# Softmax row sums on TensorE over eight key chunks instead of four, in six of the eight attention stages

### Which function is being tuned?

```python
x = x + attn_a(layernorm(x));  x = x + ffn(layernorm(x))
x = x + attn_b(layernorm(x));  x = x + ffn(layernorm(x))
...
scores = jnp.einsum('bihd,bjhd->bhij', q, k) / scale
attn = jax.nn.softmax(scores, axis=-1)        # exp, divided by its sum over j
out = jnp.einsum('bhij,bjhd->bihd', attn, v)
```

### Which lines change?

In stages 1 to 3 and 5 to 7 VectorE adds two results of four chunks once more, in every fourth batch (b % 4 == 3), and the pair of sum matmuls is issued once for eight chunks. It comes at the sixth batch of a run for its first half, and at the second batch of the next run for its second half; where the next run begins a new stage, it comes at that run's first batch, as before. The reciprocal on ScalarE and the multiplication on VectorE move one batch later with it. The buffer that a pair of chunks is added into, and the semaphore counts waited for, follow from that. Stages 0 and 4 keep sums over two chunks. The diff:

```diff
--- before.py
+++ after.py
@@ -769,15 +769,27 @@
 
             return b // 64 % 4 > 0
 
+        def adds(b):
+
+            return (0, 1, 0, 2)[b % 4]
+
+        def eighth(b):
+
+            return (b // 4 % 2) * 1024
+
+        def late(b):
+
+            return b % 64 and quads(b - 1)
+
         n_ps = []
         n_sum = []
         for b in range(512):
             n = n_ps[-1] if b else 0
-            if b and quads(b - 1) and b % 2 == 0:
-                n += 1
+            if b and quads(b - 1):
+                n += adds(b - 1)
             n_ps.append(n + 1)
             n = n_sum[-1] if b else 0
-            n_sum.append(n + (0 if quads(b) and b % 2 else 1))
+            n_sum.append(n + (0 if quads(b) and b % 4 < 3 else 1))
 
         def by_dve(p):
 
@@ -937,19 +949,20 @@
             r = RUN_OF[b]
             p, b0, b1, _ = RUNS[r]
             if quads(b):
-                pe.wait_ge(s_ps, n_ps[b + 1] + 1)
-                so = (b // 2 % 2) * 1024
+                pe.wait_ge(s_ps, n_ps[b] + 2)
+                so = eighth(b)
             else:
                 pe.wait_ge(s_ps, n_ps[b])
                 so = (b % 4) * 1024
-            if b == b0 and 0 < r <= 16:
+            first = b == (b0 + 3 if quads(b) else b0)
+            if first and 0 < r <= 16:
                 pe.wait_ge(s_sc, r)
-            elif b == b0 and r:
+            elif first and r:
                 wait_recip(pe, p - 1, False)
             for h in range(2):
                 mm = pe.matmul(SUMB[64 * h:64 * h + 64, :], ones_b[:, 0:64],
-                               PS[:, so + h * 512:so + h * 512 + 512], start=(b == b0),
-                               stop=(b == (b1 - 1 if quads(b) else b1)),
+                               PS[:, so + h * 512:so + h * 512 + 512], start=first,
+                               stop=(b == b1),
                                tile_position=(0, 64 * h))
             mm.then_inc(s_sum, 1)
 
@@ -969,9 +982,9 @@
             pe_values(pe, b, 0)
             pe_values(pe, b, 1)
             j = b - RUNS[RUN_OF[b]][1]
-            if j == 0 and b % 256:
-                pe_sums(pe, b - 2 if quads(b - 1) else b - 1)
-            elif quads(b) and j in (2, 4, 6):
+            if j == 0 and b % 256 and not late(b):
+                pe_sums(pe, b - 1)
+            elif j == 1 and late(b - 1) or quads(b) and j == 5:
                 pe_sums(pe, b - 2)
             elif not quads(b) and j == 3:
                 for i in (3, 2, 1):
@@ -979,7 +992,7 @@
             elif not quads(b) and j > 3:
                 pe_sums(pe, b - 1)
             if last:
-                pe_sums(pe, b - 1)
+                pe_sums(pe, b)
 
         def pe_block(pe, cols, out, lhs, rhs, start, stop):
 
@@ -1318,7 +1331,8 @@
                         act_exp(act, batch + 1, 0)
                         act_exp(act, batch + 1, 1)
                     r = RUN_OF[batch]
-                    if batch == RUNS[r][1] and r > 16 and batch != 256 and not by_dve(
+                    wait = 1 if late(RUNS[r][1]) else 0
+                    if batch == RUNS[r][1] + wait and r > 16 and batch != 256 and not by_dve(
                             RUNS[r][0] - 1):
                         act_recip(act, RUNS[r][0] - 1)
                     if batch == RUNS[r][1] + 1 and 9 <= r <= 16:
@@ -1417,23 +1431,37 @@
             if not quads(b):
                 so = (b % 4) * 1024
                 if b >= 4:
-                    dve.wait_ge(s_sum, n_sum[b - 4])
+                    dve.wait_ge(s_sum, n_sum[255 if b == 257 else b - 4])
+                if b == 256:
+                    dve.wait_ge(s_ps, n_ps[b] - 1)
             elif b % 2:
                 so = 2048
                 dve.wait_ge(s_ps, n_ps[b] - 1)
                 if b % 64 == 1:
                     dve.wait_ge(s_sum, n_sum[b - 3])
+            elif b % 4 == 2:
+                so = 1024 - eighth(b)
+                dve.wait_ge(s_sum, n_sum[b - 3])
             else:
-                so = (b // 2 % 2) * 1024
-                dve.wait_ge(s_sum, n_sum[b - 4])
+                so = eighth(b)
+                if quads(b - 1):
+                    dve.wait_ge(s_ps, n_ps[b] - 1)
+                    dve.wait_ge(s_sum, n_sum[b - 5])
+                else:
+                    dve.wait_ge(s_sum, n_sum[b - 4])
             pb = ((2 * b) % 6) * 1024
             dve.tensor_add(PS[:, so:so + 1024], PR[:, pb:pb + 1024],
                            PR[:, pb + 1024:pb + 2048]).then_inc(s_ps, 1)
             if quads(b) and b % 2:
-                qo = (b // 2 % 2) * 1024
+                qo = eighth(b) if b % 4 == 1 else 1024 - eighth(b)
                 dve.wait_ge(s_ps, n_ps[b])
                 dve.tensor_add(PS[:, qo:qo + 1024], PS[:, qo:qo + 1024],
                                PS[:, 2048:3072]).then_inc(s_ps, 1)
+            if quads(b) and b % 4 == 3:
+                eo = eighth(b)
+                dve.wait_ge(s_ps, n_ps[b] + 1)
+                dve.tensor_add(PS[:, eo:eo + 1024], PS[:, eo:eo + 1024],
+                               PS[:, 1024 - eo:2048 - eo]).then_inc(s_ps, 1)
 
         def dve_out_copy(dve, r):
             c, _, b1, _ = RUNS[r]
@@ -1668,13 +1696,15 @@
                     dve_normed(dve, p - 1)
                 if j == 2 and 9 <= r <= 16:
                     dve_normed(dve, r - 9)
+                if j == 2 and later and late(b0):
+                    dve_normed(dve, p - 1)
                 for ev in events:
                     dve_event(dve, ev, batch)
                 if j == 0 and 1 <= r <= 16:
                     dve_take_sums(dve, r - 1)
                 if j == 0 and later and by_dve(p - 1):
                     dve_recip(dve, p - 1, 0)
-                if j == 1 and later and not by_dve(p - 1):
+                if j == 1 and later and not by_dve(p - 1) and not late(b0):
                     dve_normed(dve, p - 1)
```

### What does the profiler show before the change?

How to read it: one execution, slowest core, us unless ns; L and a number is a source line. 1 busy time by engine, 2 the same in 40 slices (tenths; PEclk the granted TensorE clock), 3 DMA queues, 4 the chain that set the end, 5 groups by cost and what they waited for, 6 DMA issues and landing times.

```text
span 2296.1 us, 44489 instructions; the slowest of 8 cores (2276.9 to 2296.1 us)
## 1 busy us (share of the span) xinstructions
PE 2043.3 (89%) x14385; PEld 853.1 (37%) x14450; DVE 1125.2 (49%) x1687; ACT 1496.4 (65%) x1617; POOL 103.2 (4%) x170
## 2 busy tenths in 40 slices
PE   4676789998899989998899799889998999999899
PEld 2222224443344434443344233334443444344344
DVE  4566764346635474445202477663455345634401
ACT  3667787886576766773321488778887887788230
POOL 3100000000000000000100001000000000000000
PEclk8687889999999998999999899989999999999999
DMA  9747445542443243333666422213333333333455
GB/s 209 115 90 124 120 115 123 131 112 94 128 117 120 90 134 97 114 113 113 214 194 198 139 70 81 82 53 107 105 110 109 106 109 102 115 104 93 124 142 151
DMA packets 124489, 273.86 MB, mean 119 GB/s; under 512 B 14704, under 2 KB 27120, under 8 KB 121584
## 3 DMA queue, kind: packets, MB, share of 16 engines
q1 hardware_dynamic: 108240, 184.64, 27.5%
q0 software_dynamic: 12768, 80.10, 14.5%
q10 hardware_dynamic: 3264, 6.29, 0.8%
HBM read 266.12 MB, written 58.20 MB: 141 GB/s over the span
## 4 chain that ended last, share of the span: by engine, by line
PE 68%; DVE 10%; ACT 10%; issue 9%; DMA 2%; DVEq 0%; ACTq 0%; SPq 0%; POOL 0%; POOLq 0%
PE F L989 28%; PE F L987 15%; PE S L878 9%; PE OUTB L928 9%; ACT PR L1245 7%; PE SUMB L950 2%; DVE TMP L1377 2%; DVE PS L1430 2%; PE F L815 1%; DVE XT L1486 1%; PE F L813 1%; DMA q_d<-STG 1%; DMA XT<-xT 1%; DMA W<-wb 1%; DVE HN L1381 1%
## 5 line engine op out<-in xcount | busy, mean ns | idle before, releaser
L1245 ACT ACTIVATE PR<-S,ebias 128x1024 bf16<-128x1024 f32 x1024 | 1084.5, 1110 | 363.8 <-PE S L880 334.9
L1430 DVE TENSOR_TENSOR PS<-PR 128x1024 bf16<-128x1024 bf16 x512 | 351.1, 687 | 288.8 <-ACT PR L1245 286.9
L878 PE MATMUL S<-QR,KR 64*128 64x512 bf16 x1024 | 358.2, 397 | 69.7 <-ACT PR L1245 64.3
L989 PE MATMUL F<-HN,W 128*64 128x512 bf16 x3072 | 373.9, 396 | 24.4 <-DVE HN L1381 16.7
L880 PE MATMUL S<-QR,KR 64*128 64x512 bf16 x1024 | 360.9, 400 | 0.0
L989 PE MATMUL F<-H,W 128*64 128x512 bf16 x2838 | 340.0, 381 | 0.0
L928 PE MATMUL OUTB<-PR,VR 128*64 128x512 bf16 x2048 | 331.7, 405 | 5.0 <-DVE RSTD L1362 2.7
L989 PEld LDWEIGHTS F<-HN,W 128*64 128x64 bf16 x3072 | 188.7, 114 | 190.8 <-issue 42.3
L1486 DVE SCALAR_TENSOR_TENSOR XT<-F,bcols,XT 128x512 f32<-128x512 f32 x96 | 72.0, 750 | 315.0 <-PE F L987 233.9
L989 PEld LDWEIGHTS F<-H,W 128*64 128x64 bf16 x2838 | 163.1, 110 | 145.0 <-issue 0.8
L878 PEld LDWEIGHTS S<-QR,KR 64*128 64x128 bf16 x1024 | 75.8, 94 | 366.4 <-issue 361.9
(11 more groups left out here) (184 smaller groups left out, 1607.5 us busy)
## 6 DMA issues: line engine op xcount, KB each, us to landing
W<-wb SPq DMA_DIRECT2D x640, 256.0 KB, 2.7
wb<-wall POOLq DMA_DIRECT2D x24, 1024.0 KB, 10.3
QR<-q_d SPq DMA_DIRECT2D x64, 128.0 KB, 2.6
XT<-xT POOLq DMA_DIRECT2D x4, 2048.0 KB, 13.3
x_d<-XT POOLq DMA_DIRECT2D x4, 2048.0 KB, 8.5
XT<-x_d POOLq DMA_DIRECT2D x4, 2048.0 KB, 9.6
yT<-XT POOLq DMA_DIRECT2D x24, 256.0 KB, 2.9
q_d<-STG SPq DMA_DIRECT2D x28, 128.0 KB, 8.3
```

Of the source, the lines that this page charges most:

```text
L878: pe.matmul(S[:, o:o + 512], KR[0:64, ko:ko + 128], q[0:64, :], start=True, stop=True, tile_position=(0, 0))
L989: mm = pe.matmul(out[64 * h:64 * h + 64, :], lhs[:, 64 * h:64 * h + 64], rhs, start=start, stop=stop, tile_position=(0, 64 * h))
L1245: act.activation(PR[:, pb:pb + 1024], S[:, c * 1024:c * 1024 + 1024], AF.Exp, bias=ebias[:, eb:eb + 1], scale=0.125).then_inc(s_exp, 1)
L1430: dve.tensor_add(PS[:, so:so + 1024], PR[:, pb:pb + 1024], PR[:, pb + 1024:pb + 2048]).then_inc(s_ps, 1)
```

### How fast was the old version?

| | us |
|---|---|
| time, median of 3 runs | 2346.19 (2292.33 to 2394.52) |
| time of the profiled execution | 2297.84 |
| its span on the slowest core (core 4) | 2296.1 |
| spans of all cores in it | 2276.9 to 2296.1 |
| TensorE busy | 2043.3 (89%) |
| ScalarE busy | 1496.4 (65%) |
| VectorE busy | 1125.2 (49%) |

### Faster or slower?

New time over old: 1.0052, so slower.

| | before | after |
|---|---|---|
| time, median of 14 runs each, us | 2296.74 | 2306.18 |
| ratio, 95% interval | 1 | 1.0052 (1.0036 to 1.0067) |
| profiled execution, time / span, us | 2297.84 / 2296.1 | 2305.67 / 2304.6 |

The change makes the kernel slower by 0.5%, some 12 us; by the 2% mark it is the same. Two of the three runs that the forecast started from lay 2 to 4% above the third, as runs do in which one die is at a lower granted clock whatever the kernel; ratios, and medians named further down, leave such runs out, and the time before is 2297 us rather than 2346.

What follows compares the result with a forecast made beforehand. TensorE was taken to bound the kernel where the change acts. 21 us gained less 7 us given back leaves 14 us (0.6%), from the median of 2346.19 us to 2332 us, range 2272 to 2376 us.

Steps and rivals of the forecast that it cites:

- 96 pairs x 0.22 us = 21 us are on TensorE's path.: Sum matmuls in six stages: each removed pair holds TensorE's queue 0.22 us, all on its path, gaining 21 us, 0.9%.
- a busy share of 93 to 94%: TensorE where the change acts: busy 223.76 of 240 us in stage 1 and 216.39 of 230 us in stage 6.
- Most of the 66 us of additions is hidden, a third of the gain, 7 us, is given back.: VectorE: 96 added additions of 692 ns, mostly hidden in idle time; delaying instructions behind them gives back 7 us.
- VectorE's average idle time, over 100 us a stage: VectorE in the changed stages: over 100 us idle per stage, against about 11 us of added additions for each.
- a wait of ScalarE for 1.1 us: ScalarE's exponentials: they waited for VectorE's pair sums only once, for 1.1 us.
- The list of what would stand there: VectorE's queue behind three additions in a row, 2.1 us: evictions of the F banks, layer-norm steps, the next pair sum.
- The later sums and reciprocals add no wait.: Sums two batches after their data, and the later reciprocal still well before its result is needed: neither adds a wait.
- The way to the other side that the forecast named: VectorE bursts delay the eviction TensorE's next block awaits in most half runs: 33 us against 21 gained, about 2358 us.

### Why was the prediction wrong?

The forecast was a gain of 14 us, 0.6%, from 21 us saved on TensorE and 7 us given back by VectorE. Measured was a loss of 0.5%, 12 us. The forecast range of 2272 to 2376 us holds the 2306 us measured, and the kernel stayed within 2% as said, but the direction was wrong. The range was mostly the spread of the three runs behind it, so that it holds the result says nothing for the reasoning.

The main cause: the added VectorE addition (0.69 us) of a run's last batch stands in VectorE's queue ahead of the copy that empties the output bank, and TensorE's first values of the next run wait for that copy. (A run is eight batches, all keys of one head pair and one block of queries.) The delay of those values, summed over the 48 runs of the six changed stages on a core, rose from 8.4 to 20.8 us. With the copy put ahead of the addition and nothing else changed it fell to 9.3 us, and the kernel went from 1.0052 to 1.0006 of the kernel before, 10.6 us back (7.3 us by the medians, 2305.3 to 2298.0). With the additions put alone into the kernel before it rose to 21.3 us. This order accounts for 7 to 11 of the 12 us lost. It does not account for the 14 us of gain that did not come, as with the copy ahead the kernel is still no faster than before.

Step by step, with the time that the six changed stages took in one profiled execution of each kernel, mean of its cores (before 1409.1 us on its four cores at the higher clock, after 1422.7 us):

- "96 pairs x 0.22 us = 21 us are on TensorE's path." The pairs do hold that time each: the trace has 0.216 us from one pair of matmuls to the next in the streams. The Trainium skill, page "TensorE: Matmul & The Clock Gate", section "Back-to-back issue gap", gives about 216 ns as the isolated gap of a matmul of 512 columns at the full clock, and about 131 ns for a sustained stream of weight loads and matmuls. The streams here agree with the first and not with the second, and the measurement decides. But with half the pairs taken out and nothing else changed the six stages fell by only 10.2 us and the kernel went to 0.9944 (0.9916 to 0.9971). In 22 of the 48 runs the removal gave the full 0.43 us a run, 9.3 us together; in the 26 in which TensorE waits more (3.1 us a run against 0.7) it gave 1.0 us together. This term was too large, by about half in the stages and by 8 us in the ratio: a busy share of 93 to 94% had been read as no waits at all.
- "Most of the 66 us of additions is hidden, a third of the gain, 7 us, is given back." This is the step that failed. The third addition costs 17.9 us of the six stages: with it alone left out, the changed kernel goes from 1.0052 to 0.9936. 8.0 of the 17.9 us go when only the copy is put ahead of it; the other 9.9 us remain with the order mended, and they fall in eight of the 48 runs (11.0 us, the other 40 together -1.2), all of them runs in which VectorE has layer-norm steps to do too; in four of them it is 88 to 89% busy without the addition. 66 us hidden "mostly" was right (48 of them), but the forecast sized the rest from VectorE's average idle time, over 100 us a stage, and from a wait of ScalarE for 1.1 us. Neither says what stands behind the addition at a run's end, or that VectorE has next to no room in some runs. The list of what would stand there named evictions, layer-norm and the next pair sum, and left out the copy of the output bank, which the code issues right behind the additions.
- "The later sums and reciprocals add no wait." They add some. VectorE's wait for the reciprocals rose from 4.4 to 16.9 us, though with the multiplication put behind the evictions the six stages did not move (1422.6 against 1422.7 us). The late multiplication also stands ahead of evictions in batches in which VectorE hardly idles, and TensorE waits for these (4.8 to 6.4 us in the kernels with the later schedule, nothing in those without), while its waits for VectorE ahead of the sum matmuls fell from 7.9 to 3.6 us. The later schedule as a whole costs 5.9 us by the stages (1404.8 less 1398.9, both without the third addition) and 7 us by the medians; the ratios, 0.9936 against 0.9944, don't confirm it, and the two kernels ran on different chips. Its size is open.
- The way to the other side that the forecast named, a delayed eviction ahead of TensorE's next block in half of the bursts, 33 us, had the right engine and about the right kind: an instruction in VectorE's queue late for TensorE. The instruction that cost most by itself was another, the copy at a run's end, and the whole cost was 17.9 us, 8.0 of it by that copy.

Together: -10.2 for the pairs, +5.9 for the later schedule, +17.9 for the additions give the +13.6 us of the six stages, beside +12 us in the whole time. They are differences along one chain of kernels, so they must add up, and by another way they differ: put alone into the kernel before, the additions cost 15.0 us. They come from single executions; the lower clock, which the change brings with it, takes part in them with an estimated 1 to 9 us (6.7 us of the +13.6). That the order of addition and copy decides 7 to 11 us is shown three ways; that the 9.9 us beyond it fall where VectorE is fullest is read from the traces, and no run moved the additions out of those runs.

### What carries over to other kernels?

Work moved to an engine with idle time is free only where nothing urgent is queued behind it: read the queue at the place of the new instruction, find the next instruction another engine waits for, and put the new one behind it. Look at the stretches in which that engine is fullest, not at its average: here the addition, once behind the copy, cost 11 us in eight of 48 runs and nothing in the rest. A short instruction taken off the busiest engine is worth its issue distance only where the engine was not about to wait; here 96 pairs that hold 21 us were worth 10 to 15 us. An average share of 50% says nothing of either.

### What did the runs show that was not expected?

TensorE's granted clock differed between the dies of one execution. In the profiled execution of the kernel before, all cores spent 59 to 75 us of the six stages at 1.2 GHz, but those of one die spent a further 95 us or so in stretches of 3 to 10 us at a granted clock of 0.81. There pairs of matmuls start about 0.26 us apart instead of 0.216, and that die took 13 us longer, as much as the whole effect studied here. A mean over all eight cores of that execution would have put the change at +7 us instead of +13.6; stage times are to be compared with the clock beside them.
